# The first query projection and the second token pair's halves moved ahead of the stage barriers, and two layer norms moved on VectorE, in a one-core transformer kernel

**Trace summary.** One profiled execution on the slowest core, in us unless ns is written; L12 is line 12 of the kernel. 1 busy time (PEld: TensorE's weight loads), 2 busy tenths in 40 slices (PEclk: granted clock), 3 DMA queues, 4 the chain that ended last, 5 costly groups with the idle time before them and its releaser, 6 DMA issues. The chain is left out here.

```text
span 1873.5 us, 35667 instructions
## 1 busy us (share of the span) xinstructions
PE 1460.6 (78%) x11274; PEld 1244.1 (66%) x11275; DVE 1061.5 (57%) x3355; ACT 614.2 (33%) x1254; POOL 840.5 (45%) x1060
## 2 busy tenths in 40 slices
PE   3899986999997789778787889699764549699770
PEld 3788875988875558655685568588543429598650
DVE  4678755644445675567855785243554756473332
ACT  2333322444443333333323332244331213244220
POOL 4534785555552300131082006665234434656636
PEclk9979987999997889779887889899887768799785
DMA  3633323556562113222231021356323451366565
GB/s 102 208 125 113 102 74 102 163 163 156 167 179 72 57 58 105 76 63 69 67 114 52 29 80 68 107 167 158 113 76 116 141 180 57 96 157 172 158 166 179
DMA packets 175219, 215.72 MB, mean 115 GB/s; under 512 B 18800, under 2 KB 156144, under 8 KB 175088
## 3 DMA queue, kind: packets, MB, share of 16 engines
q0 software_dynamic: 28416, 77.63, 16.1%
q1 hardware_dynamic: 100976, 92.32, 15.5%
q10 hardware_dynamic: 45696, 44.05, 7.1%
HBM read 119.56 MB, written 94.37 MB: 114 GB/s over the span
## 5 line engine op out<-in xcount | busy, mean ns | idle before, releaser
L778 POOL DMA_INDIRECT rows_and_results<-normalised_by_token,rows_of_slots x336 | 318.6, 948 | 222.9 <-PE bank L1589 135.2
L718 POOL DMA_INDIRECT gathered_results<-slot_results,slot x128 | 122.7, 959 | 351.7 <-DVE combined_rows L1425 242.5
L1368 DVE TENSOR_TENSOR rows_transposed_low<-bank,rows_transposed_high 128x512 fp32r<-128x512 f32 x168 | 116.0, 691 | 258.3 <-ACT rows_transposed_high L888 173.4
L1600 PE MATMUL bank<-expert_gate_up_high,rows_transposed_high 128*128 x672 | 210.9, 314 | 35.6 <-DVE rows_transposed_low L1368 20.9
L1601 PE MATMUL bank<-expert_gate_up_low,rows_transposed_high 128*128 x672 | 194.2, 289 | 2.6 <-issue 2.6
L1602 PE MATMUL bank<-expert_gate_up_high,rows_transposed_low 128*128 x672 | 193.3, 288 | 0.0
L1755 PE MATMUL bank<-expert_down,hidden_work 128*128 x672 | 186.2, 402 | 2.9 <-DVE hidden_work L1384 2.3
L793 POOL TENSOR_SCALAR keys_high<-iota,place_in_page_of_choice 128x128 fp32r<-128x128 f32 x96 | 57.9, 603 | 271.4 <-issue 203.5
L1600 PEld LDWEIGHTS bank<-expert_gate_up_high,rows_transposed_high 128*128 128x128 f32 x672 | 132.6, 197 | 49.5 <-issue 47.8
L1600 PE MATMUL bank<-rows_transposed_high,shared_gate_up_high 128*128 128x256 f32 x512 | 161.3, 315 | 0.4 <-DVE hidden_work L1103 0.4
L1601 PE MATMUL bank<-rows_transposed_low,shared_gate_up_high 128*128 128x256 f32 x512 | 154.7, 302 | 0.0
(11 more groups left out here) (275 smaller groups left out, 3704.5 us busy)
## 6 DMA issues: line engine op xcount, KB each, us to landing
slot_results<-rows_and_results ACTq DMA_DIRECT2D x168, 256.0 KB
partial_sums<-rows_and_results SPq DMA_DIRECT2D x96, 256.0 KB, 2.1
rows_and_results<-partial_sums SPq DMA_DIRECT2D x72, 256.0 KB, 2.7
normalised_by_token<-normalised_rows SPq DMA_DIRECT2D x64, 256.0 KB, 3.1
rows_and_results<-in_L_attn_hidden_states SPq DMA_DIRECT2D x32, 256.0 KB, 3.3
normalised_rows<-partial_sums SPq DMA_DIRECT2D x24, 256.0 KB
out<-normalised_rows SPq DMA_DIRECT2D x24, 256.0 KB
rows_and_results<-normalised_by_token,rows_of_slots POOLq DMA_INDIRECT x336
```

The costliest lines, as they stand in the source:

```text
L718: gp.indirect_dma_start(into[:, t, k, :], None, ys[part], bass.IndirectOffsetOnAxis(ap=slot[:, b, k, 2 * i + t:2 * i + t + 1], axis=0))\
L778: gp.indirect_dma_start(rows[:, i % NS, t, :], None, norm_d, bass.IndirectOffsetOnAxis(ap=listed[:, page:page + 1], axis=0))\
L1368: dve.tensor_tensor(flat(xt_l[:, k]), bank[k][:], flat(xt_h[:, k]).bitcast(F32), ALU.subtract)\
L1600: pe.matmul(out_, lh, rh, start=first, stop=False)
```

**Starting point.**

| | us |
|---|---|
| median of three runs | 1879.02 |
| lowest and highest | 1878.32, 1879.64 |
| profiled execution, its own time | 1875.21 |
| its span | 1873.5 |
| busy in the span: TensorE, VectorE | 1460.6, 1061.5 |
| busy in the span: GpSimd, ScalarE | 840.5, 614.2 |

**Task.**

```
def _L0_attn_ref(hidden_states, Wq, Wk, Wv, Wo, W1, b1, W2, b2):     # 16 heads of 16
    initial = hidden_states[:, :256]
    remaining = hidden_states[:, 256:]
    comp = relu(initial @ W1 + b1) @ W2 + b2
    comp = comp.reshape(B, 64, 4, D).mean(axis=2)
    remaining_out = _cross_attn(remaining, comp, Wq, Wk, Wv, Wo)
    initial_out = _causal_self_attn(initial, Wq, Wk, Wv, Wo)
    return jnp.concatenate([initial_out, remaining_out], axis=1)

def _moe_forward(x, ...):                                           # 16 experts, top 2
    logits = flat @ router_w.T
    topk_scores, topk_idx = jax.lax.top_k(logits + router_bias, 2)
    topk_scores = softmax(topk_scores)
    out = sum over the chosen experts of score * (silu(flat @ gate) * (flat @ up)) @ down
    out = out + (silu(flat @ sh_gate.T) * (flat @ sh_up.T)) @ sh_down.T

x = x + 0.5 * _L0_ffn_ref(_layernorm(x), ...)
x = x + _L0_attn_ref(_layernorm(x), ...)
x = x + 0.5 * _L0_ffn_ref(_layernorm(x), ...)
```

**Modification.** Six things are changed; what is computed stays the same.

1. `attention_high` and `attention_low` of pair 0 with the `xf` copy, and `queries(ph, 0)`, stand at the end of the phase before, ahead of the barrier. In T1b1 and T1b2 the queries come ahead of the last seven matmuls of `invert`.
2. `token_turn(1)` on TensorE goes ahead of the last output of attention, and `token_high(1)` and `token_low(1)` go ahead of the barrier into the following T phase.
3. On VectorE, `layer_norm(1)` and `ready(2)` stand ahead of `context`.
4. `ready(3)` and `layer_norm(2)` stand ahead of `low(1)`.
5. `ready(5)` and `layer_norm(4)` stand ahead of the loop, after `ready(4)`; `layer_norm(6)` stays at i = 3.
6. The last slot of exponentials in the self attention is another buffer, with two waits on ScalarE ahead of it.

```diff
             return pt_packed[:, s_ * 3 * P:(s_ + 1) * 3 * P] if s_ < 5 else \
-                flat((work[:, 0], xa_sixth)[s_ - 5])[:, 0:3 * P]
+                flat((work[:, 0], outs[:, NS - 1])[s_ - 5])[:, 0:3 * P]
...
+            def attention_high(ph, i):
+                act.wait_ge(a_tr.sem, a_tr.done(ph["a"] + i))
+                act.activation(flat(xt_h[:, 0]), bank[0][:], ACT.Copy).then_inc(a_high.sem, 1)
+            def first_high(ph):
+                attention_high(ph, 0)
+                act.activation(flat(xf), bank[0][:], ACT.Copy).then_inc(s_xf.sem, 1)
             def attention_apply(ph, i):
...
                 for i in range(PB + 1):
-                    if i < PB and not (i == 0 and (ph["chained"] or ph["joined"])):
+                    if i < PB and not (i == 0 and ph["chained"] or i < 2 and ph["joined"]):
                         high(ph, i)
...
                     attention_apply(ph["opens"], 0)
+                    first_high(ph["opens"])
                 act.drain().then_inc(phase_done["act"].sem, 1)
...
                 steps(act, ph["pairs"], [(4, store), (0, high), (1, tanh), (3, result)], spans=spans, tail=tail)
+                if ph["opens"]:
+                    first_high(ph["opens"])
...
                 def high(i):
-                    a = ph["a"] + i
-                    act.wait_ge(a_tr.sem, a_tr.done(a))
-                    act.activation(flat(xt_h[:, 0]), bank[0][:], ACT.Copy).then_inc(a_high.sem, 1)
+                    attention_high(ph, i)
...
                 def context():
-                    act.activation(flat(xf), bank[0][:], ACT.Copy).then_inc(s_xf.sem, 1)
                     act.wait_ge(a_q.sem, a_q.done(ph["a"]))
...
                         act.wait_ge(s_st.sem, s_st.done(b, n + 1))
+                        if n == SELF_SLOTS - 1:
+                            act.wait_ge(token_stored[PB - 1].sem, 16 * ph["tokens_before"])
+                            act.wait_ge(outs_stored[NS - 1].sem, ph["ring"] * (16 // NS))
                         if n >= SELF_SLOTS:
...
-                high(0)
                 context()
...
                         token_high(ph["opens"], 0)
+                        token_high(ph["opens"], 1)
                     if i + 2 < PB:
...
                 statistics(xa(i), i)
+            def attention_low(ph, i):
+                a = ph["a"] + i
+                dve.wait_ge(a_high.sem, a_high.done(a))
+                if i == 0:
+                    dve.wait_ge(s_xf.sem, s_xf.done(a // PB))
+                dve.tensor_tensor(flat(xt_l[:, 0]), bank[0][:], flat(xt_h[:, 0]).bitcast(F32), ALU.subtract)\
+                    .then_inc(a_low.sem, 1)
...
                 for i in range(PB + 2):
-                    if i < PB and not (i == 0 and (ph["chained"] or ph["joined"])):
+                    if i < PB and not (i == 0 and ph["chained"] or i < 2 and ph["joined"]):
                         low(ph, i)
...
                             layer_norm(ph["next"], 2)
+                if ph["opens"]:
+                    attention_low(ph["opens"], 0)
                 if not ph["next"]:
...
                       between=between if host else None, tail=tail)
+                if ph["opens"]:
+                    attention_low(ph["opens"], 0)
...
                 def low(i):
-                    a = ph["a"] + i
-                    dve.wait_ge(a_high.sem, a_high.done(a))
-                    if i == 0:
-                        dve.wait_ge(s_xf.sem, s_xf.done(a // PB))
-                    dve.tensor_tensor(flat(xt_l[:, 0]), bank[0][:], flat(xt_h[:, 0]).bitcast(F32), ALU.subtract)\
-                        .then_inc(a_low.sem, 1)
+                    attention_low(ph, i)
...
                     for n in range(12):
-                        if n == 4:
-                            layer_norm(ph, 1)
                         if n == 8:
...
-                low(0)
+                layer_norm(ph, 1)
+                ready(2)
                 context(ph["a"] // PB)
-                low(1)
-                ready(2)
                 ready(3)
                 layer_norm(ph, 2)
+                low(1)
                 ready(4)
+                ready(5)
+                layer_norm(ph, 4)
                 queries_low(1)
...
                         low(i + 2)
-                    if i + 4 < PB:
+                    if 1 < i < PB - 4:
                         ready(i + 4)
-                        if i % 2:
-                            layer_norm(ph, i + 3)
+                    if i == PB - 5:
+                        layer_norm(ph, PB - 2)
                     if ph["opens"] and i >= PB - 2:
...
                 norm(PB - 1)
+                if ph["opens"]:
+                    token_low(ph["opens"], 1)
                 add(PB - 1)
...
                         rows_turned(ph["opens"], 0)
+                        queries(ph["opens"], 0)
                     if listed_late and i < 4:
...
                     rows_turned(ph["opens"], 0)
+                    queries(ph["opens"], 0)
...
                 if ph["a"] == 0:
-                    pe.wait_ge(attn_in.sem, 16 * 8)
-                    pe.wait_ge(raw_split.sem, raw_split.done(NE + 2))
                     pe.wait_ge(parity_step.sem, 2)
                 b = ph["a"] // PB
-                queries(ph, 0)
...
                     token_gate_up(ph["opens"], 0)
-                output(ph, PB - 1)
-                if ph["opens"]:
                     pe.wait_ge(a_out.sem, a_out.done(ph["a"] + PB - 2))
                     token_turn(ph["opens"], 1)
+                output(ph, PB - 1)
...
                 a = ph["a"] + i
+                if a == 0:
+                    pe.wait_ge(attn_in.sem, 16 * 8)
+                    pe.wait_ge(raw_split.sem, raw_split.done(NE + 2))
                 pe.wait_ge(a_low.sem, a_low.done(a))
...
                 for c in range(KC):
```

**Estimate beforehand.** TensorE waiting on VectorE's late addition bounds A0 to A2, GpSimd's chain of gathers A3. From 1879.0 us, −11.5 −0.9 −9.5 +2.4 +0.6 = −19.0 gives 1860.0, range 1853.5 to 1870.5.

**Effect.** The edit saved 1.3% of the run time.

The changed kernel takes 1861.45 us in the median of 4 runs (1852.38 to 1862.91), the kernel before, run beside it, 1879.33 (1878.32 to 1884.76): 17.9 us less by the medians, or 0.9905 of it. The ratio recorded for the comparison is not that of the two medians but 0.9868, 95% interval 0.9844 to 0.9892, which would be 24.8 us; so this set by itself leaves the gain open by some 7 us. The forecast was 1860.0. Two later sets of six runs of the same changed kernel, on other chips, gave 0.983 (0.9795 to 0.9865) and 0.985 (0.9798 to 0.9902), 33.4 and 25.7 us by medians.

The account below looks back on a forecast made before the run.

Parts of the forecast that it names:

- Part a: Pair loop of attention phases A0 to A2: TensorE's hole ahead of the second pair's maxima transposes goes whole, −11.5 us.
- clock term: Matmuls behind that hole in A0 to A2 run faster without it: 0.3 x 3 = −0.9 us, bounds 0 and −1.3.
- What the moved work costs: VectorE's combinations and norms at their new places ahead of low(1) and queries_low(1) cost nothing if pair 5's gather has landed.
- Part b: A3, ahead of the first last_sum: a 4.24 us gather wait and 5.30 us of work leave, −9.5 us.
- Part c: Starts of the four attention phases: queries ahead of the barrier, norm and ready(2) ahead of keys_low, +2.4 us in sum.
- VectorE's work ahead of keys_low is exposed: Rival at the phase starts: each costs 2.5 to 3.0 us instead of 0.6, +8, so 1868; chance 0.12.
- third maxima less than 1 us late: Sign for the phase starts: VectorE's third group of maxima would come less than 1 us later than before.
- Part d: Attention to tokens: second pair's transposes and halves ahead of the barrier, +0.6 us for three, bounds −1 and +1.5.
- late gather: Rival in A3: GpSimd's chain is not moved forward or VectorE delays it; Part b falls to nothing, 1869.5; chance 0.10.
- More than forecast: Rival at four phase starts: twelve query matmuls keep the higher clock, 0.92 us back each, 1856.3 or 1854.7; chance 0.12.
- slower rival: Gathers don't move forward, ready(5) stops VectorE ahead of queries_low(1): +16.2 in A0 to A2, +11.1 in A3, 1896.9; chance 0.04.

Follow-up runs that it names:

- loop_back: The changed kernel with ready(5) and layer_norm(4) put back into loop step i = 1 in all four attention phases; 1871.64 us, ratio 0.9928.
- only_loop: The kernel before with only ready(5) and layer_norm(4) moved ahead of queries_low(1), plus the exponentials' other buffer and its two waits; 1881.27 us, ratio 0.9972.
- loop_back_last: The changed kernel with ready(5) and layer_norm(4) put back into the loop in A3, the last attention phase, alone; 1863.49 us, ratio 0.9887.
- norm_early: The changed kernel with layer_norm(1) moved ahead of the barrier, behind the first low part; 1837.28 us, ratio 0.9809.
- act_shift: The changed kernel with 64 already satisfied waits added at the head of ScalarE's stream; 1841.77 us, ratio 0.9841.
- after_third: The changed kernel itself, unaltered, run a third time as yardstick on another chip; 1847.41 us, ratio 0.985.
- pe_shift: The changed kernel with 127 already satisfied waits added at the head of TensorE's stream; 1852.1 us, ratio 0.9874.
- after_again: The changed kernel itself, unaltered, run once more as yardstick on another chip; 1842.22 us, ratio 0.983.

**Why the prediction was right.**

**Part a (−11.5, clock −0.9): right in cause, the clock term too small.** The hole went whole and nothing took its place; loop_back brought it back at 3.74 us. But the stretch gained 14.8 to 15.4 us, not 12.4. The step that failed is "0.44 us a time, I take 0.3 x 3": I took the price of the slower matmuls from A0's first 6 us behind the hole and cut it down for the next pair's wait. In the kernel before the clock was 0.85 behind the hole in A0, but 0.78 and 0.79 in A1 and A2, and that part was 2.0 us longer than in only_loop, 2.3 in loop_back than in the changed kernel. So the term of −0.9 measures −2.0 to −2.3 for the hole. The other 1.4 to 2.0 us of the stretch lie ahead of the hole and are not its doing; my sum had no term for them.

**What the moved work costs (0): right.** In A0 to A2 ready(5) waits for nothing or for 0.7 us in the three profiles, and self attention of these three phases took 97.7, 91.0 and 93.3 us against 99.8. Even in only_loop, where it waits 4.5 us for its gather, self attention grew by no more than 3.6 us over three phases.

**Part b (−9.5): right, −9.7 measured, with too little slack in the reckoning.** I put the first gather 11.0 us behind pair 0's transposes in A3; it came at 11.1 to 11.4. But I let the four groups take 30.9 us to the landing of pair 5 by the trace of before, and they took 27.6 to 29.4; that stretch of the trace held two waits of 4.09 and 3.65 us for releases, where 2.0 us a group is what the three profiles mostly have. (The 0.6 us that I named there I did not subtract; with them my landing time is 1373.0.) VectorE was still idle for 3.7 to 6.4 us behind the moved work in all three profiles, where I had written "no slack". I had weighed against the change that each instruction of a group could take 0.69 us longer, which would have made it −6.7. That did not come: the groups in question took 0.94 to 1.23 us for their first instruction and landed early. The Trainium skill (SBUF — State Buffer, "SBUF: two separate sides") warns that VectorE can keep GpSimd from writing descriptors; no row of these groups shows it. loop_back_last and only_loop show the cause to be the two that the forecast named, in the sizes it named: 5.6 (forecast 5.3) for the work and 4.2 (4.24) for the gather.

**Part c (+2.4): within what can be told.** The mean of three profiles is 0.0, with +0.9, +1.8 and −2.9 in the single ones. keys_low is late, but less than forecast: in A0 it came 10.4 to 10.5 us behind the pair 0 transposes against 9.05 before, 1.4 instead of 3.0. At the same clock (only_loop and loop_back_last) it is 2.5, so the rest is the clock's luck. The rival that VectorE's work ahead of keys_low is exposed (+8) has norm_early against it, where in A1 2.2 us off that work gave 0.5. The sign "third maxima less than 1 us late" held in one of three profiles in A0 (+1.4, +3.7, −1.1). What the forecast lacked is that the same stretch varies by several us through the clock alone: the eight key matmuls took from 1.9 to 3.75 us.

**Part d (+0.6): right in the mean (+0.5).** What is certain of it is the 1.4 us ahead of the last output, for which I had 0.4 a phase; the rest moves with the clock by as much as the whole term (without part d the barriers took 56.1 and 55.2 us in two profiles, 54.0 and 53.8 in two more).

**The rivals.** The late gather did not come. *More than forecast* by fast queries: in A0 the twelve ran 1.1 to 1.2 us faster than before, but only_loop, with the start of the kernel before, had them as fast, so this can't be put down to the change; in A1 and A2 they took 2.9 us as before. The slower rival was built in only_loop. Its mechanism appeared in every phase but was mostly covered in three of four, so its price of +16.2 for A0 to A2 was wrong (3.6): I had taken the time at which queries_low(1) ran as the time at which it was due.

**What was not forecast: self attention, −4.5 in the mean, −8.7 to +1.4 singly.** The two kernels differ in where ScalarE's holes without a releaser fall. In the changed kernel none stands at the copy L943 any more, and by act_shift the place in ScalarE's stream has a part in that. That this makes the gain is argued, not shown: act_shift moved them and changed no time that can be told (0.9841 against 0.985). What ends those idle times stays open. The profile lists two DMA queues of the kind "instruction" with 78 and 53 packets. In after_third one starts at 610.52, inside A0's hole; in act_shift none starts inside A0's (608.33 to 612.16).

So the total, −19.0 forecast and −17.9 by the medians of that run, came out closer than the terms deserve, and that is luck. In the first profile the phases gave 21.0 us and 6.7 were lost elsewhere, where nothing was changed. By the recorded ratio the gain is 24.8 us, in the later sets by medians 33.4 and 25.7, and the three profiles' spans give 24.7 in the mean: the forecast was rather too small, by the clock term and by self attention.

**What to carry to other kernels.**

When work is moved to an earlier place, ask two questions of the profile: when the thing ahead of which it now stands is due, which is its consumer's next wait and not the time at which it ran, and what the moved work's own releases (here gathers) start earlier; the second was nearly half of the gain in the last phase. A hole of 4 us on TensorE cost more than itself here, 0.7 us a time, since the clock behind it was down (0.72 to 0.85 instead of 1.00). Read the granted clock ahead of the hole and behind it apart, in each phase: what is slow ahead of it has another cause and does not go with it. Compare stage lengths of two or three profiles of the same kernel before giving a cause to a difference under 1% of the time, and compare stages whose clock was the same.

**What the runs showed of the hardware.**

- ScalarE stops for 3.4 to 5.2 us in most self attentions with no releaser. 64 more instructions in its own stream moved the stop in three phases of four (act_shift), 127 more in TensorE's in none (pe_shift); two other runs had A2's moved as well without either. What ends it is not shown.
- The granted clock over the stretch of pairs 1 to 3 was 1.00 in the changed kernel (0.96 once, in A0 of after_third), and 0.82 to 0.92 before, with one hole of 3.7 to 3.9 us; loop_back repeats it (0.86, 0.86, 0.93), with the lower clock behind the hole alone (0.72, 0.74, 0.85). The lower clock cost up to 2.0 us of busy time a stretch in the kernel before; of the stretch's length 2.0 to 2.3 us over three phases came with the hole.
- The same twelve and eight matmuls at the start of A0, in code that is the same up to there, took 1.66 and 1.97 us in loop_back_last, 1.85 and 3.75 in after_again: the granted clock there differs between profiles.
- The same kernel's runs spread by 0.6 to 1.2% (1852.38 to 1862.91, 1836.17 to 1847.61, 1829.99 to 1852.96), and its profiles' spans from 1842.0 to 1859.2.
